# Logits with 64-column weights, normalisation shared with GpSimd, row clearing in the first attention steps, and expert blocks woven into the last attention turn

## What was changed

Four things are altered. The logits' weight tile has 64 columns instead of 12, the added ones zero, so each logits matmul writes 64 columns into PSUM (fewer at the end of every fourth group), and the columns beyond a tile's own 16 are written over by the tiles that follow. In the first stage ScalarE normalises two tiles of each group and GpSimd the other two, with the group's statistics; the scale and shift go straight into the rows of `x_all`, so two copies into it fall away. The 12 stores that clear the sorted buffer leave the first stage: three follow each of the first four attention steps, and the scattering of rows, three tiles a step, starts at step 4 instead of step 1. At the end of attention the last step is taken apart on TensorE, ScalarE and VectorE, and parts of expert blocks 0 to 2 stand between its parts; buffers in SBUF and PSUM that the first blocks use are assigned anew for that.

```diff
+    LW = 64
...
-        wr_sb = sb("wr_sb", [P, NL])
+        wr_sb = sb("wr_sb", [P, LW])
...
-        wbuf = [t[:].rearrange("p k n -> p (k n)")[:, 0:WB] for t in (E[0], E[1], gcB[0], gcB[1])]
-        hid = [t[:].rearrange("p k (c n) -> p (k c) n", n=P) for t in (sq, og)]
+        wbuf = [t[:].rearrange("p k n -> p (k n)")[:, 0:WB] for t in (gcB[0], gcB[1], E[0], E[1])]
+        hid = [t[:].rearrange("p k (c n) -> p (k c) n", n=P) for t in (v_sb[0], th)]
...
-        ps_logits = psVG[:].rearrange("p a (t n) -> p (a t) n", n=2 * 512 // TILES)
+        LP = 2 * 512 // TILES
+        ps_flat = psVG[:].rearrange("p a n -> p (a n)")
+        ps_logits = psVG[:].rearrange("p a (t n) -> p (a t) n", n=LP)
...
-            def clear(i, q):
-                sp.dma_start(cleared[:, bass.ds((i - 1) * 4 + q, 1), :, :].rearrange("p a n c -> p (a n) c"), blank[:]).then_inc(sort_cleared, 16)
-
-
-            sp.wait_ge(blank_made, 2)
+            def clear(k):
+                sp.dma_start(cleared[:, k:k + 1, :, :].rearrange("p a n c -> p (a n) c"), blank[:]).then_inc(sort_cleared, 16)
+
             with sp.Fori(1, GROUPS // 4 - 2) as i:
                 for q in range(4):
                     norm_step(i, q)
-                    clear(i, q)
...
-                    clear(i, q)
...
                 step(s // 2, s % 2)
+                if s == 0:
+                    sp.wait_ge(blank_made, 2)
+                for k in range(s * CLEARS // 4, (s + 1) * CLEARS // 4):
+                    clear(k)
...
-            pool.wait_ge(first_consts, 2)
+            nc.gpsimd.memset(wr_sb[:, NL:LW], 0.0).then_inc(first_consts, 1)
+            pool.wait_ge(first_consts, 3)
...
             def rstd_step(i, q):
                 g = i * 4 + q
                 pool.wait_ge(dve_stats, (g + 1) * STATS_N)
-                nc.gpsimd.tensor_tensor(rstd[:, bass.ds(g * GT, GT)], vpe[q][:], neg_half[:, 0:GT], ALU.pow).then_inc(rstd_ready, 1)
+                nc.gpsimd.tensor_tensor(x_all[:, g * GT:(g + 1) * GT, D + 2], vpe[q][:], neg_half[:, 0:GT], ALU.pow).then_inc(rstd_ready, 1)
+                if not (isinstance(i, int) and i == 0):
+                    pool.wait_ge(xt_ps_ready, g - 3)
+                pool.wait_ge(rstd_ready, g + 1)
+                for k in range(2, GT):
+                    last = nc.gpsimd.tensor_scalar(xn[q][:, k, :], x_all[:, g * GT + k, 0:D],
+                                                   mv[q][:, k, 0:1], x_all[:, g * GT + k, D + 2:D + 3],
+                                                   ALU.subtract, ALU.mult)
+                last.then_inc(xn_pool_ready, 1)
...
-                if s == 1:
+                if s == 4:
                     pool.wait_ge(dve_late, LATE)
-                    pool.wait_ge(sort_cleared, ROWS // BR * 16)
-                if s >= 1:
-                    place_rows(s - 1)
+                    pool.wait_ge(sort_cleared, CLEARS * 16)
+                if s >= 4:
+                    place_rows(s - 4)
...
             def transposes(i, q):
                 g = i * 4 + q
                 pe.wait_ge(xn_ready, g + 1)
+                pe.wait_ge(xn_pool_ready, g + 1)
...
-                    last = nc.tensor.matmul(ps_logits[:, bass.ds(g * GT + k, 1), 0:NL].rearrange("p a n -> p (a n)"), xts[q % 2][:, k * P:(k + 1) * P], wr_sb[:], start=True, stop=True)
+                    n = min(LW, (GT - k) * LP) if q == 3 else LW
+                    last = nc.tensor.matmul(ps_flat[:, bass.ds((g * GT + k) * LP, n)], xts[q % 2][:, k * P:(k + 1) * P], wr_sb[:, 0:n], start=True, stop=True)
...
-            for j in range(2):
-                step(last, j)
+            step(last, 0)
...
-            psY = [psO, psT]
+            psY = [psA[:, 0, :], psA[:, 1, :]]
...
-            project_out(last, 0)
-
             pe.wait_ge(dve_late, LATE + 4)
             pe.wait_ge(w_loaded, W_LOADS * 16)
+            scores(last, 1)
+            pe.wait_ge(qe_ready, SEQS)
+            transpose_rows(0, 0)
+            state(last, 1)
+            project_out(last - 1, 1)
             pe.wait_ge(gate_ready, SEQS)
-            transpose_rows(0, 0)
-            block_step(0, 0)
+            layer1(0, 0)
+            outputs(last, 1)
+            transpose_on(last, 0)
+            transpose_rows(0, 1)
+            project_out(last, 0)
+            block_step(0, 1)
             transpose_on(last, 1)
-            block_step(0, 1)
+            block_step(0, 2)
             project_out(last, 1)
-
-            pe.wait_ge(res_ready, SEQS)
-            for j in range(2, R):
+            for j in range(3, R):
                 block_step(0, j)
...
             def norm_tile(to, t):
                 return nc.scalar.activation(to, x_all[:, bass.ds(t, 1), 0:D].rearrange("p a d -> p (a d)"), ACT.Identity,
-                                            bias=nmr[:, bass.ds(t, 1)], scale=rstd[:, bass.ds(t, 1)])
+                                            bias=x_all[:, bass.ds(t, 1), D + 3:D + 4].rearrange("p a d -> p (a d)"),
+                                            scale=x_all[:, bass.ds(t, 1), D + 2:D + 3].rearrange("p a d -> p (a d)"))
...
-                for k in range(GT):
+                for k in range(2):
                     last = norm_tile(xn[q][:, k, :], g * GT + k)
...
-            for s in range(SEQS - 2, SEQS + 1):
-                step(s // 2, s % 2)
+            last = SEQS // 2 - 1
+            for j in range(2):
+                step(last, j)
...
-                    act.wait_ge(*[(dve_ms, SEQS * MS_N), (dve_on, SEQS)][b])
+                    act.wait_ge(*[(o_ready, SEQS - 1), (gate_ready, SEQS)][b])
...
             copy_rows(0, 0)
             block_step(0, 0)
-            copy_oT(SEQS // 2 - 1, 1)
-            for j in range(1, R):
+            square(last, 1)
+            copy_oT(last, 0)
+            block_step(0, 1)
+            copy_oT(last, 1)
+            for j in range(2, R):
                 block_step(0, j)
...
-                nc.vector.scalar_tensor_tensor(nmr[:, at], mv[q][:, :, 0], -1.0, rstd[:, at], ALU.mult, ALU.mult).then_inc(nmr_ready, 1)
+                nc.vector.scalar_tensor_tensor(x_all[:, at, D + 3], mv[q][:, :, 0], -1.0, x_all[:, at, D + 2], ALU.mult, ALU.mult).then_inc(nmr_ready, 1)
...
-                late(nc.vector.tensor_copy(x_all[:, :, D + 2], rstd[:]))
-                late(nc.vector.tensor_copy(x_all[:, :, D + 3], nmr[:]))
...
-            for j in range(2):
-                step(last, j)
+            step(last, 0)
...
-            psY = [psO, psT]
+            psY = [psA[:, 0, :], psA[:, 1, :]]
...
-                if not (isinstance(i, int) and b < 4):
-
+                if isinstance(i, int) and b < 4:
+                    dve.wait_ge(*[(e_ready, SEQS - 1), (e_ready, SEQS), (p_ready, SEQS * 2 - 2), (p_ready, SEQS * 2)][b])
+                else:
                     dve.wait_ge(gelu_done, b - 3)
...
-            dve.wait_ge(w_loaded, W_LOADS * 16)
-            dve.wait_ge(p_ready, SEQS * 2)
-            copy_w(0, 0, expert_of(0, 0))
-            mean_square(last, 1)
-            gated(last, 1)
-            copy_w(0, 1, expert_of(0, 1))
-            normed(last, 1)
-            residual(last, 0)
-            copy_w(0, 2, expert_of(0, 2))
-            e = expert_of(0, 3)
-            for j in range(3):
-                norm_rows(0, j)
-            residual(last, 1)
...
-            for j in range(R):
+            dve.wait_ge(w_loaded, W_LOADS * 16)
+            copy_w(0, 0, expert_of(0, 0))
+            norm_rows(0, 0)
+            make_gate(last, 1)
+            mean_square(last, 0)
+            decay_k(last, 1)
+            probs(last, 1)
+            gated(last, 0)
+            copy_state(last, 1)
+            normed(last, 0)
+            residual(last - 1, 1)
+            norm_rows(0, 1)
+            copy_w(0, 1, expert_of(0, 1))
+            norm_rows(0, 2)
+            copy_w(0, 2, expert_of(0, 2))
+            e = expert_of(0, 3)
+            mean_square(last, 1)
+            gated(last, 1)
+            residual(last, 0)
+            normed(last, 1)
+            e = block_step(0, 0, e)
+            residual(last, 1)
+            for j in range(1, R):
                 e = block_step(0, j, e)
...
-LATE = 6
+LATE = 4
```

More of the change, by code:

```diff
@@ L85, in build_layer @@
     BR = ROWS // (GROUPS - 4)
+    CLEARS = ROWS // BR
     WB = FF + FC + D
@@ L147, in build_layer @@
         vpe = [sb(f"vpe{q}", [P, GT]) for q in range(4)]
-        rstd = sb("rstd", [P, TILES])
-        nmr = sb("nmr", [P, TILES])
         xn = [sb(f"xn{q}", [P, GT, D]) for q in range(4)]
@@ L252, in build_layer @@
         xn_ready = sem("xn_ready")
+        xn_pool_ready = sem("xn_pool_ready")
         xt_ps_ready = sem("xt_ps_ready")
@@ L532, in _ @@
             assert c[0] == POOL_CONSTS
-            with pool.Fori(1, GROUPS // 4) as i:
+            for i in range(1, GROUPS // 4):
                 for q in range(4):
@@ L616, in logits @@
                 for k in range(GT):
```

(9 more changed lines are left out.)

## The computation

```python
xn = _layernorm(x, axis=-1)
x = x + attention(xn, Wq, Wk, Wv, Wg, Wgk, bgk, Wo, gnorm_w) + ffn(xn, gate_w, w1, b1, w2, b2)
...
# attention: 4 heads, keys of 32, values of 64, a decay for each head and token from xn @ Wgk + bgk
on = o * jax.lax.rsqrt(jnp.mean(o * o, axis=-1, keepdims=True) + EPS) * gnorm_w
return (on * (g * jax.nn.sigmoid(g))).reshape(B, N, NH * DV) @ Wo
...
# ffn
router_probs = jax.nn.softmax(x_flat @ gate_w, axis=-1)
expert_idx = jnp.argmax(router_probs, axis=-1)
for e in range(NUM_EXPERTS):
    h = jax.nn.gelu(x_flat @ w1[e] + b1[e], approximate=False)
    out = out + jnp.where(expert_idx == e, expert_w, 0.0)[:, None] * (h @ w2[e] + b2[e])
```

## Baseline

| what | value |
|---|---|
| time, median of 3 runs | 465.45 us (465.35 to 465.45) |
| the profiled execution's own time | 466.11 us |
| its span | 464.4 us |
| TensorE busy | 426.0 us, 92% of the span |
| VectorE, ScalarE, GpSimd busy | 319.1, 319.6, 292.3 us |
| TensorE's share of the chain that ended last | 89% |
| DMA | 59.65 MB, mean 128 GB/s |

### One profiled run, no edit

The page is one execution under the profiler, slowest core; times in us unless marked ns, Lnnn a source line. Parts: engine busy times, 40 slices in busy tenths (PEclk is TensorE's granted clock), DMA queues, the critical chain, the costliest instruction groups (busy, mean ns, idle before and its releaser), DMA issues.

```text
span 464.4 us, 13134 instructions
## 1 busy us (share of the span) xinstructions
PE 426.0 (92%) x3116; PEld 389.8 (84%) x3118; DVE 319.1 (69%) x951; ACT 319.6 (69%) x959; POOL 292.3 (63%) x247
## 2 busy tenths in 40 slices
PE   0989678999999999999999999969999999999990
PEld 0989656788888888898988889858999999999990
DVE  5784348877776777777677777745767777776751
ACT  3969357777878787787878778616666666666670
POOL 6650004788888888888853342413887788878884
PEclk9999999999999999999999999979999999999997
DMA  8598345456867635445442435002554445455440
GB/s 226 166 364 337 122 137 170 116 167 200 243 197 220 211 121 158 134 146 143 137 150 88 132 96 167 16 23 39 65 77 63 64 60 73 63 68 68 68 42 0
DMA packets 67926, 59.65 MB, mean 128 GB/s; under 512 B 9888, under 2 KB 58176, under 8 KB 67904
## 3 DMA queue, kind: packets, MB, share of 16 engines
q1 hardware_dynamic: 55344, 50.87, 36.6%
q0 software_dynamic: 12272, 8.54, 12.7%
q10 hardware_dynamic: 288, 0.01, 0.0%
HBM read 37.33 MB, written 22.50 MB: 129 GB/s over the span
## 4 chain that ended last, share of the span: by engine, by line
PE 89%; DVE 3%; ACT 2%; issue 2%; POOL 2%; DMA 1%; DVEq 0%; POOLq 0%; ACTq 0%
PE psVG L797 14%; PE psO L712 12%; PE psVG L682 9%; PE psT L807 7%; PE psA L695 7%; PE psO L807 7%; PE psQK L670 6%; PE psT L744 6%; PE psVG L617 5%; PE psO L725 3%; PE psA L610 3%; PE psKS L705 3%; PE psT L736 3%; PE psKS L788 1%; PE psQK L788 1%
## 5 line engine op out<-in xcount | busy, mean ns | idle before, releaser
L581 POOL DMA_INDIRECT out_dram<-yw,sidx x71 | 112.4, 1583 | 39.3 <-DVE yb L1352 19.5
L542 POOL TENSOR_SCALAR_AFFINE_SELECT E<-E 128x1024 f32<-128x1024 f32 x32 | 35.0, 1092 | 80.5 <-ACT E L949 79.1
L555 POOL DMA_INDIRECT sorted_rows<-x_all,pos_i x64 | 69.5, 1086 | 17.1 <-issue 17.1
L949 ACT ACTIVATE E<-gcB,ngc 128x128 f32<-128x128 f32 x256 | 78.4, 396 | 0.0
L712 PEld LDWEIGHTS psO<-v_sb,pr 128*128 128x128 f32 x512 | 64.7, 192 | 4.2 <-DVE pr L1236 1.7
L712 PE MATMUL psO<-v_sb,pr 128*128 128x64 f32 x512 | 64.4, 269 | 1.6 <-DVE pr L1236 1.3
L549 POOL TENSOR_TENSOR rms<-msn,neg_half 128x8 f32<-128x8 f32 x32 | 53.1, 1660 | 16.5 <-DVE msn L1218 16.5
L925 ACT ACTIVATE qb<-psQK,qmask 128x256 f32<-128x256 f32 x64 | 26.8, 470 | 48.4 <-PE psQK L670 48.4
L1214 DVE TENSOR_REDUCE ms<-sq 128x8 f32<-128x512 f32 x32 | 21.9, 685 | 37.9 <-ACT sq L958 37.9
L1236 DVE TENSOR_TENSOR pr<-psA,E 128x512 f32<-128x512 f32 x64 | 40.9, 680 | 2.2 <-POOL E L542 2.2
L797 PE MATMUL psVG<-xgT,E 128*128 128x128 f32 x288 | 40.5, 286 | 0.4 <-ACT xgT L1002 0.4
(11 more groups left out here) (161 smaller groups left out, 1001.4 us busy)
## 6 DMA issues: line engine op xcount, KB each, us to landing
gcB<-decay_rows SPq DMA_DIRECT2D x32, 512.0 KB, 4.0
sorted_rows<-blank SPq DMA_DIRECT2D x12, 396.0 KB, 4.0
xg<-sorted_rows SPq DMA_DIRECT2D x71, 66.0 KB
x_all<-in_L_attn_x_dram SPq DMA_DIRECT2D x16, 256.0 KB, 3.6
xn_transposed<-xts SPq DMA_DIRECT2D x16, 256.0 KB, 2.8
xT<-xn_transposed SPq DMA_DIRECT2D x32, 128.0 KB
out_dram<-res SPq DMA_DIRECT2D x32, 128.0 KB, 1.9
eqB<-decay_exp_rows SPq DMA_DIRECT2D x128, 16.0 KB, 1.8
```

The costliest lines, as they stand in the source:

```text
L555: nc.gpsimd.indirect_dma_start(out=sorted_dram, out_offset=bass.IndirectOffsetOnAxis(ap=pos_i[:, t:t + 1], axis=0), in_=x_all[:, t, :], in ...
L581: nc.gpsimd.indirect_dma_start(out=out_rows, out_offset=bass.IndirectOffsetOnAxis(ap=sidx[j][:], axis=0), in_=yw[j][:], in_offset=None, bo ...
L949: last = nc.scalar.activation(E[j][:, k, h * P:(h + 1) * P], gcB[j][:, k * H + h, :], ACT.Exp, bias=ngcf[:, bass.ds((s * 2 + k) * H + h, 1)])
```

## Timing with the edit

The edit cost 0.71% of the run time.

The kernel with the change takes 468.61 us (median of 8 runs, 467.80 to 469.85) where the kernel before takes 465.40 us (464.88 to 466.12): a ratio of 1.0071, 95% interval 1.0060 to 1.0083. It is 0.7% slower. The profiled span goes from 464.4 to 467.0 us. One execution on record stands in no ratio here: it was of a kernel with extra multiplications ahead of the first stage, and took 609.45 us at a mean granted clock of 0.642.

A forecast was written before the change was run, and what follows sets the result against it. It took TensorE to set the first stage's pace at 2.46 us a group, the other engines keeping up at about 2.05 us after padding. Sum: 465.45 - 5.7 (first stage) - 2.7 (last turn), about 457 us; range 452.5 to 462 us.

The forecast's parts named there:

- 5.7 us gained in the first stage: First stage: padding saves some 6.4 us over 16 groups, less narrow matmuls and GpSimd's constants; 5.7 us counted.
- the last turn: Between attention and blocks: the weave fills part of TensorE's 5.3 us of idleness; half counted, 2.7 us.
- GpSimd's price for a tile: First stage: 0.2 to 0.4 us a normalised tile on GpSimd, so 1.5 to 1.9 us a group.
- the strongest way to the slower side: First stage: GpSimd takes 1.09 us a tile, a group 3.2 us, time about 475 us; chance of slower 0.09.
- The 0.40 us a group from padding: First stage: eight 64-column passes took 1.11 us in attention against 1.51 us with 12 columns, saving some 0.40 us a group.
- the wait that it named: Last turn: ScalarE's Gelu stands ahead of the last square, on which norm, transposes and projection wait.
- the clock: Between attention and blocks: the weave should hold TensorE's granted clock up better than the 0.84 of before.
- The moved clears: Clears moved from first stage into attention, whose DMA has room: nothing counted.

## Looking back

### Why the prediction was wrong

It said 457 us, from 5.7 us gained in the first stage and 2.7 us in the last turn. The time went up from 465.40 to 468.61 us instead, because **GpSimd became the pace of the first stage and made it 5.7 us longer**; the last turn gave back 2.3 us, and the first projections behind the stage some 0.7 us. So the stage missed its forecast by 11.4 us, in two halves: GpSimd's tiles cost 5.7 us, and the 5.7 us that the wider logits were to gain were not there (the last logits end at 58.3 us with 64 columns, and at 58.6 us in the same kernel with 12).

**GpSimd's price for a tile: the step that failed first.** The prediction put a normalised tile of 128 columns on GpSimd at 0.2 to 0.4 us, scaled down from a select over 1,024 columns that took 1.09 us, and so a group at 1.5 to 1.9 us. It took 0.79 us: 1.57 us for two, and with the power (1.03 us) and the waits between them 2.75 us a group, where 2.46 us was TensorE's pace before. Giving the two tiles back to ScalarE brought the kernel from 1.0071 of the time before to 0.9922; doing the same with 12-column weights, from 1.0039 to 0.9928. So the main cause is shown by undoing it, at either width. The prediction had named this as the strongest way to the slower side, with 1.09 us a tile and 475 us, and gave a slower kernel a chance of 0.09. What failed was not the scaling by columns but the choice of the operation: the profile before also has GpSimd's select over 128 columns, and it took 0.29 us, inside the forecast for a tile. The normalisation, which subtracts one per-partition scalar and multiplies by another, took 0.80 us at that shape. A nearer row was in the profile before: VectorE does an operation of the same form, two per-partition scalars on a 128x128 tile, in the expert blocks.

The first row below is GpSimd's select in the kernel before (busy us, mean ns), the second VectorE's operation there (min/median/max ns), the third GpSimd's normalisation in the kernel after.

```profile
L489 POOL TENSOR_SCALAR_AFFINE_SELECT ident<-ident 128x128 f32<-128x128 f32 x1 | 0.3, 291 | 0.1
```

```profile
L1343 DVE TENSOR_SCALAR xgn<-xg x71: 327/342/647, 308.9 to 448.1; 128x128 f32<-128x128 f32 x71
```

```profile
L510 POOL TENSOR_SCALAR xn<-x_all,mv x32: 787/797/1181, 6.5 to 53.1; 128x128 f32<-128x128 f32 x32
```

GpSimd's normalisation takes 797 / 342 = 2.3 times as long as VectorE's operation. The Trainium skill, "GPSIMD Engine Reference", section "Engine selection", calls GpSimd about two times slower than VectorE for elementwise work on two inputs and roughly line-rate for one; the first is near what this operation with one tensor and two scalars shows, the second is not. An estimate by that page's factor of two from VectorE's 342 ns would have been 0.68 us for a tile, and 1.01 + 2 x 0.68 = 2.4 us for a group with the waits on top: no gain against 2.46 us.

**The 0.40 us a group from padding: the step that failed second.** The prediction compared eight 12-column passes of the first stage (1.51 us) with eight 64-column passes of the attention (1.11 us) and put the difference down to the width. But the two ran at different clock levels. The timeline of the changed kernel lists the padded batch with 1.73 to 1.81 us (the chain of waits, which leaves out what overlaps with the next instructions, with 1.52 to 1.60). With all four tiles on ScalarE the same padded batch is listed with 1.81 us where the granted clock is on record as 0.50, that is 1.2 GHz, and with about 1.0 us where it is on record as 0.99, 2.4 GHz. At the lower level the batch with 12 columns is listed with 1.72 us, so there the 64 columns save nothing. The profile of before carried a sign of it: four 128-column transposes took about 1.1 us in the first stage and 0.61 us in the attention, the same instruction at the same width, so a difference between these stages need not be one of width (the kernel before; start us, us):

```profile
31.07 1.09 PE L610 MATMUL psA<-ident,xn 128*128 128x128 f32 x4
31.96 1.72 PE L617 MATMUL psVG<-wr_sb,xts 128*128 128x12 f32 x8
...
303.74 0.61 PE L736 MATMUL psT<-ident,on 128*128 128x128 f32 x4
```

The granted-clock column could not have told, since it showed 1.00 in the first stage. The Trainium skill, "TensorE: Matmul & The Clock Gate", section "What's actually happening", says that the throttled level is the default; the slow start of the traces here agrees (1.08 to 1.09 us for the first four transposes, 0.66 us in the one kernel where multiplications stood right ahead of them).

**What the padding is worth.** Nothing in the changed kernel: the first stage has the same pace, 2.75 us, with 12 columns. With one tile on GpSimd instead of two it is worth about 1% (0.9837 of the time before with 64 columns, 0.9934 with 12), and the trace shows how: passes and transposes become quick together at 39.5 us, which they did in no profiled run with 12 columns. It came with quick instructions of both kinds and not with a cheaper logits pass at the same level, so it is not the gain that was predicted. Nor is it certain: with no tile on GpSimd the quick stretches came too in the profiled execution, yet the medians with 64 and 12 columns (462.1 and 462.59 us) cannot be told apart, and with one tile, 64 columns and extra multiplications ahead of the stage the profiled execution stayed slow through the whole stage. How the padding came to it, no run here shows.

**The last turn.** Right in the wait that it named, wrong about the clock, and near in size partly by luck. The prediction counted half of TensorE's 5.3 us of idleness, 2.7 us; 2.3 us were measured. It said that ScalarE's Gelu now stands ahead of the last square, on which the norm, the transposes and the projection wait. The timeline after shows a projection held up that way (start us, us, line; idle time before it in brackets):

```profile
310.09 1.28 ACT L1035 ACT_TABLE_LOAD   x1
311.39 1.14 ACT L1035 ACTIVATE v_sb<-psVG,gcB 128x128 f32<-128x128 f32 x4
312.40 0.61 ACT L979 ACTIVATE sq<-psO 128x512 f32<-128x512 f32 x1
312.88 0.61 ACT L986 COPY oT<-psT 128x512 f32<-128x512 f32 x1
...
313.54 2.08 PE L758 MATMUL psT<-wo_sb,oT 128*128 128x128 f32 x8 [3.77 <-ACT oT L986]
```

TensorE waits 3.77 us for a copy that stands behind a table load, a Gelu and a square, and works at the lower level after it: the projection of 2.08 us takes 1.05 us in steady attention steps. This one wait is all the idleness that is left in the turn, 18.80 - 15.03 = 3.77 us where it was 5.34 us. The granted clock over the turn is 0.82; the prediction hoped for better than the 0.84 of before. What the turn gives back also varies with the clock: from the scores of the last attention step to a second layer in the last full turn of blocks, the seven profiled executions with this turn were 2.1 to 3.6 us shorter than the kernel before. The 3.6 us are of the kernel that differs from the changed one only by 12 columns; there the granted clock was back at 1.00 by 317 us, and in the changed kernel it was still 0.50 from 318 to 319 us.

**The moved clears.** Predicted and measured at nothing: scores of steps 1, 2 and 3 follow each other by 7.75 and 8.37 us, and by 7.74 and 8.47 us before. Nor did the first stage get quicker without them: with 12 columns and all tiles on ScalarE a group took 2.45 us, against 2.46 us before.

**The first projections behind the stage.** The prediction had no term for them, and they ran 0.65 us quicker. The same instructions change their price in the middle of them, in the kernel before (first two rows) at about 65.9 us, 2.5 us after the projections began, and in the kernel after (last two) at about 70.2 us, 1.1 us after they began:

```profile
65.22 0.63 PE L682 MATMUL psVG<-w_lo,x_hi 128*128 128x512 f32 x1
66.22 0.39 PE L682 MATMUL psVG<-w_lo,x_hi 128*128 128x512 f32 x1
```

```profile
69.67 0.41 PE L684 MATMUL psQK<-x_lo,w_hi 128*128 128x256 f32 x1
70.26 0.28 PE L684 MATMUL psQK<-x_lo,w_hi 128*128 128x256 f32 x1
```

In the kernel with extra multiplications the passes of the second kind took 0.41 us at a recorded clock of 0.50 and 0.28 us at 1.00, so this is the clock's rise, which came earlier within the projections. Why it did is open.

### What to carry to other kernels

A price for a TensorE instruction is only comparable with another of the same clock level: check it on an instruction that both stages share, here the transposes, before a difference is put down to shape. When work moves to an engine, take the price of the same operation from any engine that does it in the trace, with a margin, and multiply out that engine's whole period; here a price carried over between shapes of one operation better than between operations of one shape (GpSimd at 128 columns: 0.29 us for a select, 0.80 us for the normalisation). A share of one tile in four instead of two made this change a gain of 1.6%.

### What the runs showed of the hardware

The granted-clock column reads 1.00 from the start of a trace to the first recorded change, even where TensorE works at its lower level: 1.06 to 1.09 us for four transposes under a column of 1.00 and under one of 0.50, and 0.61 us at the recorded higher level. A rise of the clock before that first recorded change does not show in the column either; the same instruction's price shows it, as 0.63 and then 0.39 us in the first projections. With 18 multiplications of the identity ahead of the first stage the level was high behind them, fell after TensorE had been idle between 7.2 and 11.4 us but for one set of transposes, and was on record as 0.50 from 12 to 64 us. GpSimd took 1.03 us to raise a 128x4 tile to the power -1/2 and 0.80 us to normalise a 128x128 tile, for which VectorE's operation of the same form takes 0.34 us.
